# Causal mask of the main attention set by GpSimd on the split probabilities, with a ring of five and moved steps

## The edit

The masking matmul on the diagonal blocks (L656) goes, with its two operands. In its place GpSimd zeroes the upper triangle of the first 128 columns after the split, in one selection over high and low parts; pv of these blocks waits for it. The ring of probabilities goes from 4 to 5 and the lag of pv from 2 to 3 slots. The slots of projections, rope, adapter, results and transfers are moved, and GpSimd's work, which had run in program order with no tie to slots, is cut into steps tied to slots.

```diff
-        self.ring = 4
-        self.lag = 2
+        self.ring = 5
+        self.lag = 3
...
-            mm = pe.matmul(bank[:, 0:q1 - q0], kst[:, j % 4, kt * P:(kt + 1) * P], qst[:, j % 4, q0:q1],
-                           start=True, stop=True)
-            if diag:
-                mm = pe.matmul(bank[:, 0:P], ident16[:], mask_main[:], start=False, stop=True, skip_group_check=True)
-            mm.then_inc(SA.st_ready, 1)
+            pe.matmul(bank[:, 0:q1 - q0], kst[:, j % 4, kt * P:(kt + 1) * P], qst[:, j % 4, q0:q1],
+                      start=True, stop=True).then_inc(SA.st_ready, 1)
...
+        def pool_mask(pool, g, k):
+
+            kt, q0, q1 = HA.main[k % HA.n]
+            u = HA.slots * g + k
+            if q0 != kt * P:
+                return
+            pool.wait_ge(SA.lo_done, u + 1)
+            diagonal = prob[:, :, u % HA.ring, 0:P]
+            pool.affine_select(out=diagonal, in_=raw(diagonal), compare_op=ALU.is_ge, fill=0.0, base=0,
+                               pattern=[[0, 2], [1, P]], channel_multiplier=-1).then_inc(SA.masked, 1)
...
-            pe.wait_ge(SA.lo_done, u + 1)
+            if q0 == kt * P:
+                pe.wait_ge(SA.masked, MASKS * g + masks_before(k + 1))
+            else:
+                pe.wait_ge(SA.lo_done, u + 1)
...
-        PROJECT_AT = {Q0: range(41, 48), Q1: range(0, 7), K0: range(7, 14), K1: range(14, 21), V0: range(25, 30), V1: range(30, 35)}
-        KEYS_VALUES_AT, TURN_KEYS_AT = range(21, 25), 26
-        SCORES_AT, TURN_V_AT = (36, 37), (38, 39)
-        COPY_OUT_AT = {0: Q0, 7: Q1, 14: K0, 21: K1, 30: V0, 35: V1}
-        ADAPTER_EVICT, ADAPTER_OUT_AT = 25, (37, 38)
-        ROPE_DVE_AT, ROPE_HI_AT = (1, 8, 15, 22), (4, 11, 18, 25)
-        ADAPTER_KEYS_DVE, VALUES_AT = 27, (39, 40)
-        RECIPROCALS = 6
-        WEIGHTS, STACKS = (16, 30, 36), (27, 29, 39, 1)
-        DENOMINATORS, STORE, ADAPTER_STORE = 4, 14, 41
+        PROJECT_AT = {Q0: range(42, 48), Q1: range(0, 6), K0: range(6, 12), K1: range(12, 18), V0: range(25, 30), V1: range(30, 35)}
+        KEYS_VALUES_AT, TURN_KEYS_AT = range(18, 22), 24
+        SCORES_AT, TURN_V_AT = (36, 37), (39, 40)
+        COPY_OUT_AT = {0: Q0, 6: Q1, 12: K0, 18: K1, 30: V0, 35: V1}
+        ADAPTER_EVICT, ADAPTER_OUT_AT = 22, (37, 38)
+        ROPE_DVE_AT, ROPE_HI_AT = (1, 7, 13, 19), (7, 11, 17, 23)
+        ADAPTER_KEYS_DVE, VALUES_AT = 25, (41, 42)
+        RECIPROCALS = 7
+        ROPE_POOL_AT = ((2, 3, 9), (8, 10, 13), (14, 15, 19), (20, 21, 25))
+        ADAPTER_ZERO, RESULT_ADD, RESULT = 6, 11, 16
+        WEIGHTS_POOL_AT = ((26, 27, 28), (31, 32, 33), (42, 43, 44))
+        WEIGHTS, STACKS = (9, 24, 36), (26, 28, 40, 3)
+        DENOMINATORS, STORE, ADAPTER_STORE = 7, 19, 41
...
+            for k in range(HA.slots):
+                pool_mask(pool, g, k)
+                for i, at in enumerate(ROPE_POOL_AT):
+                    if k in at:
+                        pool_a_rope(pool, g + 1, i, at.index(k))
+                if k == RESULT_ADD and not first:
+                    a_result_add(pool, g - 1)
+                if k == RESULT and not first:
+                    a_result(pool, g - 1)
+                for p, at in enumerate(WEIGHTS_POOL_AT):
+                    if k in at and more >= 2:
+                        pool_a_weights(pool, g + 2, p, (at.index(k),))
```

More of the change, by code:

```diff
@@ L138, in build_program @@
         ident = keep("ident", [P, P], F32)
-        ident16 = keep("ident16", [P, P], BF16)
-        mask_main = keep("mask_main", [P, P], BF16)
         at_raw = keep("at_raw", [P, CC, AK], F32)
@@ L195, in build_program @@
         att = Region(keep.at)
-        phl = att.split("prob", [P, HA.ring, HALF])
+        prob = att("prob", [P, 2, HA.ring, HALF], F32R)
+        phl = [prob[:, s] for s in range(2)]
         y = att("y", [P, T], F32)
@@ L317, in __init__ @@
                 self.y_rows = [sem(f"{n}y_rows{i}") for i in range(2)]
-                self.aux = sem(f"{n}aux")
+                self.aux, self.masked = sem(f"{n}aux"), sem(f"{n}masked")
                 self.w_in = [sem(f"{n}w_in{i}") for i in range(3)]
@@ L322, in __init__ @@
                 self.src_hi, self.src_lo = sem(f"{n}src_hi"), sem(f"{n}src_lo")
-                self.v_hi, self.v_lo, self.fill = sem(f"{n}v_hi"), sem(f"{n}v_lo"), sem(f"{n}fill")
+                self.v_hi, self.v_lo = sem(f"{n}v_hi"), sem(f"{n}v_lo")
                 self.aug_in = [sem(f"{n}aug_in{i}") for i in range(2)]
@@ L491, in pool_start @@
             pool.memset(ident[:], 0.0).then_inc(c_set, 1)
-            pool.memset(mask_main[:], 0.0).then_inc(c_set, 1)
             pool.memset(mask_max[:], 0.0).then_inc(c_set, 1)
             pool.memset(raw(ak_cur[:]), 0.0).then_inc(c_set, 1)
-            pool.wait_ge(c_set, 4)
+            pool.wait_ge(c_set, 3)
             row_minus_column = dict(base=0, pattern=[[-1, P]], channel_multiplier=1)
@@ L498, in pool_start @@
                                **row_minus_column).then_inc(c_set, 1)
-            pool.affine_select(out=mask_main[:], in_=mask_main[:], compare_op=ALU.is_ge, fill=MASKED,
-                               base=0, pattern=[[1, P]], channel_multiplier=-1).then_inc(c_set, 1)
             pool.affine_select(out=mask_max[:, HALF - P:HALF], in_=mask_max[:, HALF - P:HALF], compare_op=ALU.is_ge, fill=MASKED,
                                **row_minus_column).then_inc(c_set, 1)
[L503 to L506, removed]
+            pool.wait_ge(c_set, 5)
+            pool.memset(raw(kst[96:98, :, :]), 1.0).then_inc(c_set, 1)
+            pool.wait_ge(c_set, 6)
+            pool.memset(raw(vst[:, :, :, 2 * HD:VROW]), 1.0).then_inc(c_set, 1)
             for part in range(3):
@@ L519, in dve_start @@
         def dve_start(dve):
-            dve.wait_ge(c_set, 7)
-            dve.tensor_copy(ident16[:], ident[:])
+            dve.wait_ge(c_set, 5)
             for t in range(TT + 2):
@@ L530, in pe_start @@
         def pe_start(pe):
-            pe.wait_ge(c_set, 7)
+            pe.wait_ge(c_set, 5)
             early_products = [mm for part in range(2) for mm in pe_project(wq[part], halves=(0,), out=FIRST_BANKS[part])]
@@ L650, in pe_scores @@
             kt, q0, q1 = HA.main[c]
-            diag = q0 == kt * P
             bank = main_bank(u)
-            mm = pe.matmul(bank[:, 0:q1 - q0], kst[:, j % 4, kt * P:(kt + 1) * P], qst[:, j % 4, q0:q1],
-                           start=True, stop=True)
-            if diag:
-                mm = pe.matmul(bank[:, 0:P], ident16[:], mask_main[:], start=False, stop=True, skip_group_check=True)
-            mm.then_inc(SA.st_ready, 1)
+            pe.matmul(bank[:, 0:q1 - q0], kst[:, j % 4, kt * P:(kt + 1) * P], qst[:, j % 4, q0:q1],
+                      start=True, stop=True).then_inc(SA.st_ready, 1)
         def act_exp(act, g, k):
@@ L682, in dve_lo, with masks_before @@
                               raw(phl[0][:, u % HA.ring, 0:q1 - q0]), ALU.subtract).then_inc(SA.lo_done, 1)
+        def masks_before(k):
+            return sum(HA.main[i % HA.n][0] * P == HA.main[i % HA.n][1] for i in range(k))
+        MASKS = masks_before(HA.slots)
+        def pool_mask(pool, g, k):
[7 more added lines that the diff above has]
+                               pattern=[[0, 2], [1, P]], channel_multiplier=-1).then_inc(SA.masked, 1)
         def value_slot(g, j):
@@ L999, in dve_first_lo, with pool_a_rope @@
                               ALU.subtract).then_inc(SA.src_lo if half else early_dve, 1)
-        def pool_a_rope(pool, g, i):
+        def pool_a_rope(pool, g, i, step):
             n, p, cols = rope_count(g, i), i // 2, slice(i % 2 * HALF, (i % 2 + 1) * HALF)
[L1004 to L1010, removed]
+            if step == 0:
+                pool.wait_ge(turned, n)
+                pool.tensor_tensor(turn[:, cols], turn[:, cols], cos[:, cols], ALU.mult).then_inc(cos_done, 1)
+            elif step == 1:
+                pool.wait_ge(cos_done, n)
+                pool.wait_ge(sin_done, n)
+                pool.tensor_tensor(turn[:, cols], turn[:, cols], rot[:], ALU.add).then_inc(rope_done, 1)
+            else:
+                pool.wait_ge(SA.src_hi, n)
+                pool.tensor_tensor(src[p][1][:, cols], turn[:, cols], raw(src[p][0][:, cols]),
+                                   ALU.subtract).then_inc(SA.src_lo, 1)
         def sp_a_weights(sp, g, p):
@@ L1028, in pool_a_weights_lo, with pool_a_weights @@
             pool.tensor_tensor(wq[p][1][:], wq_raw[p][:], raw(wq[p][0][:]), ALU.subtract).then_inc(SA.w_lo, 1)
[L1030 to L1034, removed]
+        def pool_a_weights(pool, g, p, steps=range(3)):
+            for step in steps:
+                if step == 0:
+                    pool.wait_ge(SA.w_in[p], 16 * g + 16)
+                    pool.tensor_copy(wq[p][0][:], wq_raw[p][:]).then_inc(SA.w_hi, 1)
+                    continue
+                if step == 1:
+                    pool.wait_ge(SA.w_hi, 3 * g + p + 1)
```

(32 more changed lines are left out.)

## The computation

```python
def _L0_attn_a_ref(x, w_attn, w_proj, adapter_wte, gating):
    ...
    q = _apply_rope(q, cos, sin)
    k = _apply_rope(k, cos, sin)
    scores = jnp.einsum('bhqd,bhkd->bhqk', q, k) / jnp.sqrt(jnp.asarray(hd, x.dtype))
    causal = jnp.tril(jnp.ones((T, T), bool))
    scores = jnp.where(causal, scores, jnp.asarray(-jnp.inf, x.dtype))
    attn = jax.nn.softmax(scores, axis=-1)
    y = jnp.einsum('bhqk,bhkd->bhqd', attn, v)
    ...
    ascores = gating[0] * jax.nn.softmax(ascores.astype(jnp.float32), axis=-1).astype(q.dtype)
    y = y + jnp.einsum('bhqk,xhkd->bhqd', ascores, av)
    y = y.transpose(0, 2, 1, 3).reshape(B, T, C)
    return jnp.einsum('btc,oc->bto', y, w_proj)

x = x + _L0_attn_a_ref(_layernorm(x, axis=-1), ...)
x = x + _L0_ffn_ref(_layernorm(x, axis=-1), ...)
x = x + _L0_attn_b_ref(_layernorm(x, axis=-1), ...)
x = x + _L0_ffn_ref(_layernorm(x, axis=-1), ...)
```

## The kernel as it stood

| what | value |
|---|---|
| time, median of 3 runs | 1135.34 us (1135.24 to 1237.51) |
| profiled execution, its own time | 1135.25 us |
| its span, slowest core | 1133.5 us (cores 1125.2 to 1133.5) |
| busy: PE, PEld, DVE, ACT, POOL | 1033.4, 788.6, 753.2, 568.9, 309.6 us |
| granted clock of that core, share of full speed | 0.961 |
| the masking matmuls (L656) run from | 100.5 to 751.5 us |

### One profiled run, no edit

One profiled execution on the slowest core, in us unless ns is written; L12 is line 12 of the kernel. 1 busy time (PEld: TensorE's weight loads), 2 busy tenths in 40 slices (PEclk: granted clock), 3 DMA queues, 4 the chain that ended last, 5 costly groups with the idle time before them and its releaser, 6 DMA issues.

```text
span 1133.5 us, 15635 instructions; the slowest of 8 cores (1125.2 to 1133.5 us)
## 1 busy us (share of the span) xinstructions
PE 1033.4 (91%) x5304; PEld 788.6 (70%) x5304; DVE 753.2 (66%) x1826; ACT 568.9 (50%) x1175; POOL 309.6 (27%) x189
## 2 busy tenths in 40 slices
PE   2988999999999999999999967889998999998858
PEld 2766767777767777777777744558885888886647
DVE  7754868777767777777678669872575335826752
ACT  3504667766667676676677665671212010216710
POOL 2113343524424425335324101050032000014310
PEclk9978999999999999999999988899998999997979
DMA  7042143252242432432341351528202003115101
GB/s 243 1 103 72 34 108 91 58 136 58 79 116 60 106 91 82 103 86 81 90 96 52 67 123 52 173 63 296 75 1 74 1 2 130 74 51 113 56 1 37
DMA packets 39469, 94.47 MB, mean 83 GB/s; under 512 B 13502, under 2 KB 14558, under 8 KB 39390
## 3 DMA queue, kind: packets, MB, share of 16 engines
q1 hardware_dynamic: 39102, 92.43, 30.3%
q0 software_dynamic: 288, 1.05, 0.3%
HBM read 47.09 MB, written 10.44 MB: 51 GB/s over the span
## 4 chain that ended last, share of the span: by engine, by line
PE 69%; DVE 12%; SPq 6%; DMA 5%; ACT 4%; issue 4%; ACTq 0%; DVEq 0%
PE banks L801 16%; PE banks L1815 14%; PE banks L702 8%; PE banks L587 5%; PE banks L653 4%; SPq L639 3%; PE banks L455 2%; PE banks L828 2%; DMA kst<-srck_lo 2%; PE banks L2049 2%; PE banks L2154 2%; PE banks L1235 2%; DVE prob_lo L681 2%; ACT prob_hi L674 2%; PE banks L1805 1%
## 5 line engine op out<-in xcount | busy, mean ns | idle before, releaser
L665 ACT ACTIVATE banks<-banks 128x512 f32<-128x512 f32 (+3 forms) x384 | 184.6, 481 | 152.1 <-PE banks L656 84.0
L681 DVE TENSOR_TENSOR prob_lo<-banks,prob_hi 128x512 fp32r<-128x512 f32 (+3 forms) x384 | 211.0, 550 | 13.2 <-ACT prob_hi L674 12.7
L674 ACT CAST prob_hi<-banks 128x512 fp32r<-128x512 f32 (+3 forms) x384 | 185.1, 482 | 8.3
L614 DVE CUSTOM_DVE_ANT_0 banks<-banks,mask_max 128x384 f32<-128x384 f32 (+3 forms) x256 | 126.0, 493 | 73.3 <-PE banks L587 72.0
L587 PE MATMUL banks<-kst,qst 96*128 96x512 f32 (+3 forms) x384 | 155.4, 407 | 12.9 <-DMA kst<-srck_lo 7.5
L653 PE MATMUL banks<-qst,kst 98*128 98x512 f32 (+3 forms) x384 | 139.0, 362 | 10.6 <-DVE prob_lo L681 8.4
L702 PE MATMUL banks<-prob_hi,vst 128*66 128x512 f32 (+3 forms) x384 | 134.1, 350 | 5.6 <-ACT y_out L717 4.9
L617 DVE TENSOR_REDUCE m_part<-banks 128x1 f32<-128x512 f32 x128 | 88.2, 689 | 76.3 <-PE banks L587 76.2
L801 PE MATMUL banks<-xt_hi,wq_hi 128*128 128x512 f32 x336 | 134.6, 401 | 1.3 <-DVE vst L908 1.3
L801 PE MATMUL banks<-xt_lo,wq_hi 128*128 128x512 f32 x336 | 133.9, 399 | 0.0
L801 PE MATMUL banks<-xt_hi,wq_lo 128*128 128x512 f32 x336 | 133.7, 398 | 0.0
(11 more groups left out here) (279 smaller groups left out, 1977.0 us busy)
## 6 DMA issues: line engine op xcount, KB each, us to landing
wq_raw<-w_qkv_dram SPq DMA_DIRECT2D x24, 512.0 KB, 4.1
X<-x_in_dram SPq DMA_DIRECT2D x8, 1024.0 KB, 9.8
qst<-srcq_hi SPq DMA_DIRECT2D x64, 128.0 KB, 2.4
kst<-srck_hi SPq DMA_DIRECT2D x64, 128.0 KB, 2.4
w_raw<-w_base_dram SPq DMA_DIRECT2D x12, 512.0 KB, 5.6
qst<-srcq_lo SPq DMA_DIRECT2D x32, 128.0 KB, 2.4
kst<-srck_lo SPq DMA_DIRECT2D x32, 128.0 KB, 2.5
y<-y_out SPq DMA_DIRECT2D x64, 64.0 KB, 2.0
```

What stands on the lines that cost most here:

```text
L614: dve.tensor_tensor_reduce(out=scores, in0=scores, in1=mask_max[:, HALF - (k1 - k0):HALF], scale=1.0, scalar=LOWEST, op0=ALU.add, op1=ALU. ...
L665: act.activation(scores, scores, ACT.Exp, scale=SCALE_A).then_inc(SA.exp_done, 1)
L674: act.copy(phl[0][:, u % HA.ring, 0:q1 - q0], main_bank(u)[:, 0:q1 - q0]).then_inc(SA.hi_done, 1)
L681: dve.tensor_tensor(phl[1][:, u % HA.ring, 0:q1 - q0], main_bank(u)[:, 0:q1 - q0], raw(phl[0][:, u % HA.ring, 0:q1 - q0]), ALU.subtract).t ...
```

## Measured

Change in run time: +0.74%.

The changed kernel took 1144 to 1145 us (1145.06 and 1143.91), where the kernel before took 1134.4 to 1135.3 us: a ratio of 1.0074, 95% interval 1.0057 to 1.0091. It is 0.7% slower.

What follows compares the result with a forecast made beforehand. TensorE was taken to bound the seven groups with filler, busy 84 to 85 of some 86 us each. The sum was 1135 - 22 + 12, rounded down a little for lag 3's slack to 1123 us, range 1109 to 1137 us.

Steps and rivals of the forecast that it cites:

- The masking matmuls, 0.09 us each and 20 us in all: On TensorE, 224 masks removed in the seven groups with filler, at 0.09 us each, save 20 us.
- What moved, 12 us: Cost of the moved work: 8 us for denominators sent later by SyncE and 4 us for packed filler.
- the extra lag, a little: Slack added by pv's lag of 3, for which the sum was rounded down a little to 1123 us.
- GpSimd "works only a third of the time, and the extra slot covers a selection": GpSimd's 256 selections, some 0.5 us each, fit; 1.8 us more lag covers one behind a 1.3 to 2.4 us step.
- The later denominators, 8 us: SyncE sends denominators a slot or more later, delaying the next head's row maxima: up to 1.3 us in six groups.
- Packed filler, 4 us: Filler in 38 slots instead of 42: four more slots a group at VectorE's pace, some 0.15 us each.
- ScalarE's stall for the stacks, 2 us of gain: ScalarE's 13.9 us stall for the stack's transfer should end with the later rope step, and may give 2 us.
- The other side: Strongest way to a slower kernel: late masks and a whole slot of waiting for maxima, 1135 - 22 + 20 + 11 + 4 = 1148 us.
- late masks: In-order GpSimd waits for rope's partners; four masks a group reach TensorE 0.7 us late, 20 us in seven groups.
- a whole slot of waiting for maxima: Row maxima behind the later denominators cost a whole slot of 1.8 us, 11 us instead of 8.
- 22 us of gain: Gain booked in the forecast: 20 us from the removed masking matmuls and 2 us from ScalarE's stall.

Runs made afterwards that it cites:

- the kernel meant to show it: GpSimd's mask with the filler slots of the kernel before, but GpSimd's result steps in slots 11 and 12 instead of 8 and 12: 1122.28 and 1123.07 us.

## Afterwards

### Why the prediction was wrong

The forecast was 1123 us, 1109 to 1137, and the changed kernel took 1144 to 1145 us against 1134 to 1135 before.

**The main cause.** Two things were done, and each was settled with the other held still. The new order of slots costs 18 to 28 us: with the mask on GpSimd the kernel took 1144.5 us in the new slots and 1126.3 us in those of before, with the mask on TensorE 1145.3 and 1117.1 us (in both comparisons the denominators also go behind the row maxima, and GpSimd's result steps and the store stand earlier). Moving the mask gains nothing: in the new slots GpSimd's mask took 1144.5 us and TensorE's 1145.3 us; in the slots of before, with nothing else different, GpSimd's took 1126.3 us and TensorE's 1117.1 (0.9896 and 0.9821 of the kernel before, on two chips), and with GpSimd's result steps moved 1122.3 to 1123.1 against 1117.1 on one chip. What remains, the ring of five and lag of three with those few transfers and steps reordered and the mask left on TensorE, is a gain of 1.8% (ratio 0.9821, 0.9801 to 0.9841), some 20 us. The loss of the change is the new order's loss of 28 us, less that gain.

**The masking matmuls, 0.09 us each and 20 us in all: the step that failed.** The price of one was rather low. From a score matmul to the first filler matmul behind it the stretch fell by 0.13 us in the mean, 0.54 to 0.41 us in a pair of 512 and 384 columns. The error was to book it as time of the kernel, because TensorE was busy 84 to 85 of some 86 us a group (in the slowest core's trace it is 75 to 81 of 79 to 83 us behind the first group). With the masking matmuls put back and nothing else changed the kernel took 1145.3 us against 1144.5, and not 20 more. What took the 20 us is in the rows of these two kernels. Without the masks TensorE is busy 13 us less and waits that much longer: its wait for VectorE's probabilities is 15.5 us instead of 6.0. VectorE, with the same work, is busy 766.1 us instead of 743.6, as its sine product takes 1138 ns instead of 706 and its small maximum 578 ns instead of 179, both held by GpSimd operations that the masks put in their way. That this holding is what the wait comes from is argued from these rows; no run removed it alone.

**What moved, 12 us, and the extra lag, a little: both too small, and they cancel by luck.** The order's loss is 28 us where the mask is on TensorE, and the ring, the lag and the few steps that went with them gave 20 us back. Net that is 8 us of loss, near the 10 or so that were booked, so nearly all of the miss of 21 us is the masks' gain that did not come.

**GpSimd "works only a third of the time, and the extra slot covers a selection".** For the selection that was right: one took 407 ns. No wait of TensorE's matmuls for GpSimd stands in the changed kernel, and 3.7 us of them in a kernel with GpSimd's mask in the slots of before. What was missed is what the masks do to GpSimd's other work. Each mask waits for VectorE's low part, so GpSimd, which had gone ahead as data came, now walks in step with the slots. In the changed kernel that shows on VectorE, as said. In the slots of before it shows on the rope too, whose steps come later: ScalarE waited 44.1 us for it with GpSimd's mask and 2.3 us with TensorE's, with the exponentials behind it, and TensorE's wait for the probabilities was 24.0 us against 5.2. In the changed kernel ScalarE's wait for the rope is only 7.5 us (2.3 before). A share of a third was a mean, and said nothing about order.

**The later denominators, 8 us: right in mechanism and size.** TensorE's wait for the row maxima rose from 2.0 to 14.3 us. With the denominators put behind the maxima, and nothing else, the kernel took 1136.3 us, 8 us less, and the wait was 2.6 us.

**Packed filler, 4 us: not priced alone.** The wait for the result's copy grew from 4.9 to 10.7 us, and to 8.9 us with the masks on TensorE. The wait for the probabilities isn't the filler's: with the masks on TensorE it is 6.0 us in the new slots and 8.4 us before. No run undid the filler by itself. Together with the rope's, the adapter's and the result's slots it is in the 10 to 20 us that are left of the 18 to 28 when the denominators' 8 are taken off.

**Waits that were not seen.** The values' low part now comes one slot ahead of the filler that needs it, where there had been two: 1.3 us in each of seven groups. Moving the values one slot forward took the wait from 9.2 to 2.8 us and the time down by only 2 us, as the waits for the row maxima (14.3 to 17.0 us) and for the maximum's bank (4.0 us) took its place. And GpSimd's result multiplication in slot 16 holds back the rows of y; SyncE, in its order, sends the third head's row maxima behind them. With the result steps alone moved forward, the cores with a granted clock of 0.95 or more took some 4 us less (1134.1 against 1138.0 us in the mean span, on two chips).

**ScalarE's stall for the stacks, 2 us of gain: right that it ends** (13.9 us before, no such row after, though a wait for GpSimd's rope grew from 2.3 to 7.5 us), and the wait of TensorE for the stacks fell from 7.5 to 1.1 us. 

**The other side.** The strongest way to it was put at 1148 us, by late masks and a whole slot of waiting for maxima. The time lay near it and the maxima were part of the reason, but masks that come late to TensorE were not: the sum is near because it books 22 us of gain and 20 us of late masks, and neither came.

What stays open: whether GpSimd's mask would pay where its steps never hold VectorE, as the kernel meant to show it still held one sine product in each group; how much of the 1.8% is the ring and the lag and how much the order of the transfers, and what single slot of the new order costs the rest.

### What to carry to other kernels

When work is taken from the busiest engine, ask which wait ends next in that stage, and price the gain only up to there; nearly full busy time of an engine whose ends are modelled is no proof that it alone sets the pace. An engine with time to spare isn't free if its program is in order: tying a small new step to another engine's progress ties everything behind it too. Here that cost at least as much as 256 matmuls did, and one way it did so was to change which of two engines that hold each other up starts first. Transfers that the next head's work needs go ahead of those that only a later result needs, in the program of the engine that issues them; one such swap was worth 8 us here.

### What the runs showed of the hardware that was not expected

An operation of VectorE on two SBUF tiles stands still while GpSimd runs an addition or a multiplication that began before it. In the changed kernel VectorE's maximum of 128x4 elements, 0.16 us when alone, took 2.06 us beside GpSimd's multiplication, and ended with it (213.27 against 213.24); in the last group a product of 0.55 us took 2.33 us in the same way:

```profile
210.84 2.40 POOL L1097 TENSOR_TENSOR vt<-y,vt 128x1024 f32<-128x1024 f32 x1
211.21 2.06 DVE L616 TENSOR_TENSOR m_part<-m_part 128x4 f32<-128x4 f32 x1
```

```profile
703.56 2.35 POOL L1097 TENSOR_TENSOR vt<-y,vt 128x1024 f32<-128x1024 f32 x1
...
703.93 2.33 DVE L1465 SCALAR_TENSOR_TENSOR a_e<-a_e,gate,a_s 128x320 f32<-128x320 f32 x1
```

The one that starts first isn't held. Before the change VectorE's sine product began 0.05 us ahead of GpSimd's cosine product and kept its 0.69 us, while GpSimd's took 1.80 us where an undisturbed one took 1.28; after the change the cosine products of the third and fourth rope started first, and VectorE's mean rose from 692 to 1138 ns:

```profile
426.34 0.69 DVE L947 TENSOR_TENSOR rot<-rot,sin 128x512 f32<-128x512 f32 x1
426.39 1.80 POOL L1005 TENSOR_TENSOR turn<-turn,cos 128x512 f32<-128x512 f32 x1 [14.23 <-DVE rot L945]
...
L947 DVE TENSOR_TENSOR rot<-rot,sin 128x512 f32<-128x512 f32 x28 | 19.4, 692 | 1.0
```

```profile
L961 DVE TENSOR_TENSOR rot<-rot,sin 128x512 f32<-128x512 f32 x28 | 31.9, 1138 | 1.0
```

The sine product alone took 12.5 us more, where all of VectorE was busy 13 us more. The Trainium skill says so in "SBUF — State Buffer", section Terms: VectorE and GpSimd arbitrate for one pair of ports, which is held for a full instruction, so that the loser blocks and doesn't share. By that rule, the traces agree: the held operations end 0.03, 0.35 and 0.56 us after GpSimd's, and take 0.16, 0.55 and 0.69 us when alone, so that they did little or nothing before.

The end of GpSimd's operation need not free VectorE's. In the kernel with GpSimd's result steps in slots 11 and 12 a sine product that began at 438.61 outlasted the multiplication (to 439.35), the two selections behind it and a cosine product (to 441.32), and ended at 441.86. In other groups of the same trace it ended 0.55 us behind the multiplication or behind the second selection, after 1.26 or 1.99 us.
